# A layer's 2 MB weight load issued as four column blocks

## What was changed

The load of a layer's slot, one DMA with 128 rows of 16 KB, is issued as four DMAs of 128 rows of 4 KB, one behind the other on the same queue. The matching wait of TensorE counts all four. No other line is changed.

```diff
@@ -467,7 +467,7 @@
                 l, j, g = place(n)
                 if g == 0:
                     if j == 0:
-                        e.wait_ge(s_wl[l % 2], 16 * (l // 2 + 1))
+                        e.wait_ge(s_wl[l % 2], 64 * (l // 2 + 1))
                     if n == 0:
                         e.wait_ge(n_h, 2)
                     if l:
@@ -1531,7 +1531,8 @@
                 e.dma_start(d, v).then_inc(s_wb[i], 16)
 
             def layer_weights(l):
-                e.dma_start(WL[:, l % 2, :], wl[l]).then_inc(s_wl[l % 2], 16)
+                for c in range(0, 4 * INNER, INNER):
+                    e.dma_start(WL[:, l % 2, c:c + INNER], wl[l][:, c:c + INNER]).then_inc(s_wl[l % 2], 16)
 
             def ffn_weights(l):
                 i = l % 2
```

## What the kernel has to compute

```python
def attn_layer(x, Wqkv, qs, ksc, Wo):
    qkv = x @ Wqkv                                   # 128 x 3072
    q, k, v = split into 16 heads of 64
    q = rotary(l2norm(q) * qs); k = rotary(l2norm(k) * ksc)
    out = local_attention(q, k, v)                   # windows of 32 tokens, each looks one window back
    return out @ Wo                                  # 1024 x 128

def _L0_ffn_ref(x, ...):
    for i in range(6):
        x = attn_layer(shift_tokens(x), Wqkv[i], q_scale[i], k_scale[i], Wo[i]) + x
        x = ffn_layer(shift_tokens(x), ln_g[i], ln_b[i], W1[i], b1[i], W2[i], b2[i]) + x
    return x

def reference(...):
    h = layernorm(x) * (1 + ca) + sa
    x = x + ga * _L0_attn_ref(h, ...)                # 16 heads, 256 tokens
    h = layernorm(x) * (1 + cb) + sb
    x = x + gb * _L0_ffn_ref(h, ...)                 # the six local layers
    ...                                              # second modulation from here on
    x = x + ga * _L1_attn_ref(h, ...)                # flash attention, 16 heads
    x = x + gb * _L1_ffn_ref(h, ...)                 # fp4 quantised gated net
    return x
```

## Baseline

| | us |
|---|---|
| median of three runs | 419.78 (417.78, 419.78, 431.5) |
| profiled execution: span of the slowest core (core 4) | 419.9 |
| spans of the eight cores | 409.3 to 419.9 |
| TensorE busy | 375.8 (89%) |
| ScalarE busy | 297.6 (71%) |
| VectorE busy | 287.3 (68%) |
| GpSimd busy | 212.0 (50%) |
| DMA queue 1 | 10396 packets, 22.54 MB, 17.0% of 16 engines' span |
| six layer loads, 2048 KB each | median 10.4 from issue to landing |

### One profiled run, no edit

The page is one execution under the profiler, slowest core; times in us unless marked ns, Lnnn a source line. Parts: engine busy times, 40 slices in busy tenths (PEclk is TensorE's granted clock), DMA queues, the critical chain, the costliest instruction groups (busy, mean ns, idle before and its releaser), DMA issues.

```text
span 419.9 us, 18277 instructions; the slowest of 8 cores (409.3 to 419.9 us)
## 1 busy us (share of the span) xinstructions
PE 375.8 (89%) x7609; PEld 311.4 (74%) x7609; DVE 287.3 (68%) x825; ACT 297.6 (71%) x906; POOL 212.0 (50%) x243
## 2 busy tenths in 40 slices
PE   6899897999989999999999999999998896699795
PEld 5677576788868888878778888888887784565473
DVE  3488626386766787778777676767676556999475
ACT  2478625589886989888888888888888473456251
POOL 1147516675765666666667575857473000556100
PEclk8899998799998999999999999999999999699998
DMA  7994032000061003300250016000000000000000
GB/s 158 317 320 145 0 121 83 3 5 3 5 201 55 5 3 118 140 3 4 74 183 5 3 23 233 4 3 5 4 3 3 2 2 1 2 0 2 0 2 12
DMA packets 10477, 23.69 MB, mean 56 GB/s; under 512 B 1086, under 2 KB 8476, under 8 KB 9628
## 3 DMA queue, kind: packets, MB, share of 16 engines
q1 hardware_dynamic: 10396, 22.54, 17.0%
HBM read 22.40 MB, written 0.13 MB: 54 GB/s over the span
## 4 chain that ended last, share of the span: by engine, by line
PE 69%; DVE 16%; issue 5%; ACT 5%; POOL 2%; DMA 1%; SPq 1%; DVEq 0%; ACTq 0%; POOLq 0%
PE PS L482 12%; PE PS L519 7%; PE PS L504 6%; PE PS L560 6%; PE PS L534 5%; PE PS L573 5%; PE PS L517 4%; PE PS L1033 4%; PE PS L529 3%; PE PS L598 2%; DVE bm L1215 2%; PE PS L611 2%; DVE rq L805 2%; PE PS L1060 2%; DVE SH L1228 2%
## 5 line engine op out<-in xcount | busy, mean ns | idle before, releaser
L703 ACT ACTIVATE SH<-PS,nb,rq 128x64 f32<-128x64 f32 x192 | 75.4, 400 | 11.2 <-DVE nb L820 10.9
L959 POOL TENSOR_TENSOR qk<-t,rt 128x512 f32<-128x512 f32 x48 | 61.9, 1291 | 18.0 <-DVE t L794 13.3
L967 POOL TENSOR_TENSOR SH<-SH,rs 128x256 f32<-128x256 f32 x48 | 29.4, 613 | 70.9 <-DVE rs L829 47.4
L950 POOL TENSOR_TENSOR rt<-rt,LT 128x512 f32<-128x512 f32 x48 | 61.6, 1283 | 6.9 <-DVE rt L784 5.3
L482 PE MATMUL PS<-XS,WL 128*128 128x128 f32 x384 | 56.0, 292 | 1.7 <-DVE XS L332 0.6
L482 PEld LDWEIGHTS PS<-XS,WL 128*128 128x128 f32 x384 | 50.7, 202 | 4.5 <-issue 1.8
L560 PEld LDWEIGHTS PS<-lpt,lv 32*64 32x64 f32 x1728 | 31.1, 134 | 14.8 <-issue 13.0
L560 PE MATMUL PS<-lpt,lv 32*64 32x64 f32 (+1 forms) x1728 | 36.1, 221 | 5.5 <-issue 2.5
L669 ACT ACTIVATE sq<-PS 128x512 f32<-128x512 f32 x48 | 28.3, 589 | 17.5 <-DVE rt L784 17.5
L703 ACT ACTIVATION_READ_ACCUMULATOR SH<-PS,nb,rq 128x1 f32 x192 | 38.0, 198 | 0.0
L784 DVE STREAM_SHUFFLE rt<-PS 128x512 f32<-128x512 f32 x48 | 35.6, 741 | 0.4
(11 more groups left out here) (198 smaller groups left out, 844.5 us busy)
## 6 DMA issues: line engine op xcount, KB each, us to landing
WL<-in_wl SPq DMA_DIRECT2D x6, 2048.0 KB, 10.4
WB<-in_w SPq DMA_DIRECT2D x8, 512.0 KB, 7.5
W<-in_f SPq DMA_DIRECT2D x6, 341.0 KB
WM<-in_wmod SPq DMA_DIRECT2D x2, 384.0 KB, 6.8
W<-in_f SPq DMA_DIRECT2D x6, 128.0 KB
TAB<-in_tabs SPq DMA_DIRECT2D x1, 512.0 KB, 9.5
WG<-in_wgu SPq DMA_DIRECT2D x2, 128.0 KB, 6.8
W<-in_f SPq DMA_DIRECT2D x6, 42.5 KB
```

What stands on the lines that cost most here:

```text
L703: x = e.activation(pe_[:, p, u * DH:(u + 1) * DH], PS[:, B_ITEM[n % 2], u * DH:(u + 1) * DH], ACT.Exp, bias=nb[:, p, u:u + 1], scale=rq[:, ...
L950: e.tensor_tensor(x, x, table, ALU.mult).then_inc(s_t2, 1)
L959: e.tensor_tensor(qk[:, p, :], t1[:, p, :], rt[:, p, :], ALU.add).then_inc(s_add, 1)
```

## A guess before measuring

The prediction took TensorE as the bound where the change acts, with the loads hidden. A path sum of 0 and a 0.5 us gain from the 418.8 us base gave 418.4 us, between 415.5 and 421.5.

## On the chip

The edit cost 0.56% of the run time.

| | before | after |
|---|---|---|
| median, us | 421.18 (20 runs) | 422.67 (20 runs) |
| profiled execution, span of the slowest core, us | 419.9 | 417.2 |
| ratio of the times | | 1.0056, 95% interval 1.0031 to 1.0081 |

The changed kernel is slower by 0.56%, about 2.4 us: a small difference, but clear of the scatter. The median of before rose from 419.78 us with three runs to 421.18 us with twenty. The two profiled executions stand the other way round: each is one execution on its slowest core. A difference of half a per cent has to be looked for in all eight cores, stage by stage.

A forecast was written before the change was run, and what follows sets the result against it.

The forecast's parts named there:

- That no reader waits for the weights: Projections reading WL: never wait for a load; layers 2 to 5 are needed about 45 us later, median landing 10.4 us.
- The issues of SyncE: Layer loads: three more issues of 0.34 us each, 18 in all, about 6 us of SyncE, which otherwise waits.
- the sum on the path is therefore 0: Path to the kernel's end: hidden loads and extra issues on a waiting SyncE add 0.
- The term of 0.5 us gained by 4 KB rows: TensorE's waits during loads: 4 KB rows delay instruction fetching less, giving back perhaps 1 us, counted as 0.5 us.
- The way to the other side that it named: Loads of layers 2 to 5: four times the descriptors lengthen TensorE's waits, 1.7 us each, some 7 us, 426 us.
- The level: Whole kernel before the change: taken as 418.8 us, the middle of the two lower runs, 417.8 and 419.8 us.

## Looking back

### Why the prediction was wrong: the load was hidden, its company was not

The prediction said: the loads are off the critical path, so the sum is 0; a small gain of 0.5 us may come because shorter rows let TensorE's instruction fetch through; 418.4 us. Measured were 422.67 us against 421.18 before, ratio 1.0056 (1.0031 to 1.0081). That the change stays within 2% came true, but not by the mechanism: the one term that was to show had the wrong sign.

**Main cause.** TensorE's own instructions come through the DMA engines that carry the weights: 60 transfers of 16 KB. Four quarter loads queued at once hold up the block that TensorE asks for during the load for longer than one load does: its transfer starts 3.7 us instead of 3.2 us late on the mean, counted from the earliest point of TensorE's progress at which any run had this block under way. TensorE stands still until its block is there: each of its longer waits (over 0.4 us) ends 2.2 to 2.7 us after the start of such a transfer. These issue waits grow from 2.91 to 4.07 us a core in the local layers (+1.16), and a fall of its granted clock to 0.50 for 3.4 us follows on six cores instead of one. One such fall costs 1.24 us (the same instructions took 4.67 us instead of 3.43), so five more on eight cores are 0.78 us a core (1.06 us if each costs the whole 1.7 us that 3.4 us at half the clock can cost). The two sum to 1.9 to 2.2 us; the four layers with the loads in them took 182.19 us instead of 179.82, +2.37 us, and the 113 us ahead of them 113.10 instead of 113.30. The timed 0.56% of 421 us is 2.4 us.

The runs, each against the kernel before:

| kernel | ratio of times | issue waits, 60 to 335 us | falls of the clock, cores of 8 | first block under a load late by | last packet of a load starts after | four layers |
|---|---|---|---|---|---|---|
| before: one load, rows of 16 KB | 1 | 2.91 us | 1 | 3.2 us | 7.8 us | 179.82 us |
| changed: four quarters at once, 4 KB | 1.0056 | 4.07 | 6 | 3.7 | 9.2 | 182.19 |
| the same for layers 2 to 5 only | 1.0084 | 3.59 | 4 | 3.6 | 9.3 | 181.43 |
| one load, rows of 4 KB | 1.0009 | 2.65 | 2 | 3.15 | 8.7 | 179.87 |
| four loads of 32 partitions, 16 KB | 1.0437 | 14.5 | 8 | 6.2 | 11.3 | 199.4 |
| sixteen loads, 1 KB | 0.9908 | 1.20 | 0 | 1.3 | 12.2 | 177.65 |
| loads of layers 2 to 5 left out | 0.9866 | 1.02 | 0 | 0.5 | none | 177.42 |

Point by point:

- **That no reader waits for the weights** was right. The quarters land after 7.9 us at the median, the reader comes one layer later, and in no trace does TensorE wait for a load of a layer.
- **The issues of SyncE**, counted as 6 us in all, cost about 15 us (SyncE's time in the layer loads is 2.4 us a core before and 17.5 us after), and SyncE's next work after the first two layer loads is not at 57.32 us: it issues feed-forward weights behind each of them. Neither cost anything, as SyncE otherwise waits and the start of the kernel took no longer.
- **That the sum on the path is therefore 0** was the step that failed. It counted who waits for the load, and gave nothing but a small gain for what shares the DMA engines with it; what the runs show there is a cost of 2.4 us. The kernel before already paid for it: with the loads of layers 2 to 5 left out, their stretches held no issue wait at all, where they had held 1.96 us, and the kernel took 1.3% less.
- **The term of 0.5 us gained by 4 KB rows** had the wrong sign and the wrong reason. One load with rows of 4 KB took 1.0009 (0.9979 to 1.0039) of the time of before: the row size does nothing by itself. What the change adds is four DMAs at once (and rows that lie 16 KB apart in HBM, where those of the one load lay one behind the other).
- **The way to the other side that it named**, longer waits of TensorE under the loads, is what happened, but for another reason than the number of descriptors, and at 2.4 us instead of the 7 us it was priced at. It was set aside too lightly: the trace of before showed a 1.70 us issue wait inside a load, and behind it, from 127.2 us on, 3.4 us at half the clock (a granted clock of 0.95 in the stretch from 127.0 to 162.3 us), which the prediction did not look at.
- **The level** was off as well: 418.8 us was taken as the time of before from the lower two of three runs, and twenty runs have 421.18. Of the 4.3 us between forecast and measured median, 2.4 are this base, more than half.

How the block comes to be late is seen in part. With the load handed out in sixteen pieces at 0.5 us each, the block is late by 1.3 us although the load goes on for 12.2 us; with quarters of 4 KB rows, each issued after the one before had landed, by 0.95 us on the mean (on one core by 0.5 and 0.1 us under two loads, where the first quarter was through when the block was asked for, and by 3.2 and 2.8 us under the other two, where the second quarter had been issued 0.7 and 0.3 us ahead of it). When the block starts, 89% of the load's packets have started with one load, 85% with four quarters, 39% and 30% in those two kernels. How long the load lasts does not decide it, then, and the row size alone does not either; that it is what stands queued when the block is asked for fits all these runs, and is the likeliest reading, not a shown one. The Trainium skill's page "DMA: Bandwidth & Descriptors", section "Queues, rings and completion order", says that each DMA engine takes turns between the queues it has work for, a whole packet of descriptors at a time. By that rule a block waits for the packet in hand and not for the whole queue. The traces agree in that it starts before the load's last row (6.1 us after the issue where the last row starts at 8.4, for the first load of before); how many rows go together no trace here shows, and most of the load is ahead of the block. The Trainium skill's page "Runtime: NRT & Kernel Launch", section "Instruction fetch mechanics", says that instructions come in blocks of 16 KiB, 256 instructions, over a DMA queue of the sequencer's own, and that the cost of crossing into a new one is mostly hidden. The traces agree on the size (60 transfers of 16 KB for 15,218 matmuls and weight loads of TensorE), and on "hidden" where no big load is under way: without the loads, 1.0 us of issue waits a core is left in 275 us.

Open are three things. Why four queued quarters hold a block up by 0.5 us more than one load with the same rows is not shown. Within a kernel, the block under a load is the later the longer the load lasts: over the 32 loads of a trace the correlation is 0.78 before and 0.64 after, with about 0.5 us of lateness for 1 us of load, and the changed kernel's loads last longer (last packet 9.2 us after the issue, 7.8 before). But one load of 4 KB rows lasts 8.7 us and its blocks are no later than before. With the quarters issued one by one the time did not fall (1.0037, 0.9971 to 1.0104) although the waits under the load went to 0.33 us. A part of that is shown: SyncE, held in its waits for the quarters, issued the feed-forward weights right behind the last one, and the block asked for then was about 2.0 us late instead of 0.5. Whether pacing alone would have given the time back is not known. And the kernel without the loads gained 5.6 us: 2.4 in the four layers, 2.1 because its cores differ less (the slowest stands 1.9 us above their mean instead of 4.0), and about 1.2 that no stretch explains.

### What to carry to other kernels

A transfer that nobody waits for can still cost, through what shares the DMA engines with it: where the busiest engine issues tens of instructions in a microsecond, look for issue waits inside each large load, for the start of an instruction transfer just ahead of their end, and at the granted clock behind them. Splitting a background load into a few DMAs issued at once made that company worse here and not better (0.56%), while pieces small enough that issuing them paces the load were better than one load (0.9% faster with sixteen of 128 KB). Pacing by waits of the issuing engine is another matter: it holds back every load that this engine issues behind them. For a difference of half a per cent, compare the same stretch of instructions on all cores; the slowest core's span of one execution pointed the wrong way here.

### What the runs showed of the hardware that was not expected

- An issue wait of 2.0 to 2.3 us in the middle of dense matmuls was followed by 3.4 us at a granted clock of 0.50 on every core that had one at the first load, and so was the 1.70 us of before. Waits of 1.15 us were not followed by one on four cores of before, but were on one core after the change.
- Loads of 2 MB cut into four of 32 partitions each took 1.20 us for a 16 KB packet instead of 0.72 us, and the kernel took 4.4% more time, though TensorE never waited for a load.
- Without a load under way, a block of TensorE's instructions started 0.5 us late on the mean, with 2 MB queued 3.2 us, and with four loads of 32 partitions 6.2 us.
